# Query rows of an attention kernel turned by VectorE instead of TensorE, with the modulation moved into the weights

### What does this kernel compute?

```python
def _ada_ln(x, c, W_ss, b_ss):
    mu = jnp.mean(x, axis=-1, keepdims=True)
    var = jnp.mean((x - mu) ** 2, axis=-1, keepdims=True)
    h = (x - mu) / jnp.sqrt(var + EPS)
    ss = jax.nn.silu(c) @ W_ss + b_ss
    scale, bias = jnp.split(ss, 2, axis=-1)
    return (1.0 + scale)[:, None, :] * h + bias[:, None, :]

xq = _ada_ln(x_q, t_vec, Wss_q, bss_q)
xkv = _ada_ln(x_kv, t_vec, Wss_kv, bss_kv)
q = (xq @ Wq + bq).reshape(B, Lq, nh, dh)
kv = (xkv @ Wkv + bkv).reshape(B, Lkv, 2, nh, dh)
k, v = kv[:, :, 0], kv[:, :, 1]
scores = jnp.einsum('bqhd,bkhd->bhqk', q, k) / jnp.sqrt(jnp.float32(dh))
attn = jax.nn.softmax(scores, axis=-1)
out = jnp.einsum('bhqk,bkhd->bqhd', attn, v).reshape(B, Lq, H)
return x_q + (out @ Wp + bp)
```

### Which lines change?

The main loop's rows are no longer turned by TensorE. Each block's normalised rows are loaded from DRAM by quarters (four transfers, in each of which the partitions of one quarter receive 128 columns of every row), and VectorE turns 32x32 squares of the whole 128x2048 tile in one instruction at t = 18 of a block's first unit. Contraction rows so come in another order, and the query weights, their modulation and the first block are laid out to match. The scale goes into the query weights and the shift into the query bias, once, in the prologue. In a block's first unit the projection of the last head group is cut into three parts (176, 168 and 168 columns) over 12 steps, in place of two halves over 8. The residual rows get two buffers, and the addition of the output bias to them moves from the first unit to the third. Block 1's rows now also go through DRAM.

```diff
--- before.py
+++ after.py
@@ -146,7 +147,7 @@
             acc2 = odd[0]
             on = part(8).rearrange("p (g q) -> p g q", g=NG)
             r_b = part(9).rearrange("p (g q) -> p g q", g=NG)
-            xy = part(10).rearrange("p (j f) -> p j f", j=TPB)
+            xy = [part(i).rearrange("p (j f) -> p j f", j=TPB) for i in (10, 13)]
             y_sb = part(11).rearrange("p (j f) -> p j f", j=TPB)
 
             wkv = arena[:, 0:2 * W].rearrange("p (t n) -> p t n", t=FT)
...
+
+            def v_job(s, j):
+                return v_before(s) + j + (1 if s == 1 and j >= 2 else 0)
 
 
 
             OUT_CUTS = (0, 176, 344, QB)
+
+            def q_parts(m):
+                return 3 if m == NG - 1 else 2
+
+            def q_cols(m, i):
+                return slice(OUT_CUTS[i], OUT_CUTS[i + 1]) if m == NG - 1 else halves_of(i)
+
+            def q_last(b, m):
+                return "q", b, m, q_parts(m) - 1
 
             def schedule():
                 jobs = []
@@ -267,12 +288,8 @@
                             if b > 0:
                                 jobs.append(("q", b, 3, 0))
                                 jobs.append(("l", u - 1))
-                                jobs.append(("q", b, 3, 1))
-                            if b + 1 < NB:
-                                jobs.append(("x", b + 1, 0))
+                                jobs.extend(("q", b, 3, i) for i in range(1, q_parts(3)))
                             jobs.append(("p", b))
-                            if b + 1 < NB:
-                                jobs.extend(("x", b + 1, f) for f in range(1, FT))
                             if b > 0:
                                 jobs.extend(("y", b - 1, 0, i) for i in range(2))
...
@@ -674,17 +691,17 @@
                         if c == KB - 1:
                             sp.dma_start(cin[c % 2][0:TAIL, 1, :], ctx2[NT * P:LKV, :]).then_inc(c_in[c % 2], 16)
 
-                    def load_x(b):
-
+                    def load_quarters(b):
+                        i, use = stage(b)
                         if b == 1:
-                            sp.wait_ge(t_ready, FT * (2 + 1))
-                        elif b >= 2:
-                            i, use = stage(b)
-                            sp.wait_ge(job_done, DONE["x", b - 1, FT - 1] + 1)
-                            sp.wait_ge(xs_out[i], 16 * (use + 1))
-                        src = x2 if b < 2 else h_dram
-                        sp.dma_start(xin[:, :, :], src[b * QB:(b + 1) * QB, :].rearrange("(j p) f -> p j f", p=P)
-                                     ).then_inc(x_in, 16)
+                            sp.wait_ge(h_ready, 3)
+                        else:
+                            sp.wait_ge(turned, b - 1)
+                        sp.wait_ge(xs_out[i], 16 * (use + 1))
+                        for r in range(HG):
+                            src = h_dram[b * QB:(b + 1) * QB, r * P:(r + 1) * P]
+                            sp.dma_start(xin[rows_of(r), :, :].rearrange("p j f -> p (j f)").rearrange("p (k f) -> p k f", f=P),
+                                         src.rearrange("(k p) f -> p k f", p=DH)).then_inc(x_in, 16)
...
@@ -797,13 +814,10 @@
                                          src.broadcast_to([DH, groups, QB])).then_inc(r_in, 16)
 
                     def load_xy(b):
-                        if b == NB - 1:
-                            sp.wait_ge(job_done, DONE["x", b, FT - 1] + 1)
-                        elif b > 0:
-                            sp.wait_ge(y_added, TPB * b)
-                        dst = xin if b == NB - 1 else xy
-                        sp.dma_start(dst[:, :, :], x2[b * QB:(b + 1) * QB, :].rearrange("(j p) f -> p j f", p=P)
-                                     ).then_inc(xl_in if b == NB - 1 else xy_in, 16)
+                        if b > 1:
+                            sp.wait_ge(y_added, TPB * (b - 1))
+                        sp.dma_start(xy[b % 2][:, :, :], x2[b * QB:(b + 1) * QB, :].rearrange("(j p) f -> p j f", p=P)
+                                     ).then_inc(xy_in, 16)
...
+                    sp.dma_start(xin[:, :, :], x2[0:QB, :].rearrange("(j p) f -> p j f", p=P)).then_inc(x_in, 16)
+                    for r in range(HG):
+                        sp.dma_start(wq[rows_of(r), :, :], Wq[r * P:(r + 1) * P, :].rearrange("(t p) n -> p t n", p=DH)
+                                     ).then_inc(wq_in, 16)
...
@@ -900,12 +916,12 @@
                             if more:
                                 load_kv(u + 1, 2)
                             load_tail(u)
-                            if g == 0 and b + 2 < NB:
-                                load_x(b + 2)
+                            if g == 1:
+                                load_xy(b)
+                            if g == 1 and b + 2 < NB:
+                                load_quarters(b + 2)
                             if g > 0 and b > 0:
                                 store_y(b - 1, g)
-                            if g == 0 and b == NB - 1:
-                                load_xy(b)
...
@@ -976,9 +995,18 @@
                                                   ident[:, 0:P:DH], start=True, stop=True)
                         mm.then_inc(v_done, 1)
 
+                    def query_bias():
+                        pe.wait_ge(wq_in, 16 * HG)
+                        pe.wait_ge(v_taken, BIAS_JOB - 1)
+                        for m in range(NG):
+                            for k in range(FT):
+                                mm = nc.tensor.matmul(bank[:, 5 + 2 * (BIAS_JOB % 2), m:m + 1], wq[:, k, m * P:(m + 1) * P],
+                                                      mod[:, 0, FT + k:FT + k + 1], start=(k == 0), stop=(k == FT - 1))
+                        mm.then_inc(v_done, 1)
+
                     def transposes(s):
                         kind, c = SEQ[s]
-                        src = xin if kind == "x" else cin[c % 2]
+                        src = o_all if kind == "x" else cin[c % 2]
                         pe.wait_ge(h_ready, s + 1)
                         for f in range(FT):
...
@@ -1111,12 +1141,15 @@
 
                     def project_queries(u, b, m, half, k):
                         job = ("q", b, m, half)
+                        cols = q_cols(m, half)
                         if k == 0:
                             free(job)
+                        if k == 0 and m == 0 and half == 0:
+                            pe.wait_ge(turned, b)
                         for c in range(HG):
                             col = m * P + c * DH
-                            mm = nc.tensor.matmul(bank[rows_of(c), side_bank(u), halves_of(half)], wq[:, k, col:col + DH],
-                                                  xt[:, k, halves_of(half)], start=(k == 0), stop=(k == FT - 1),
+                            mm = nc.tensor.matmul(bank[rows_of(c), side_bank(u), cols], wq[:, k, col:col + DH],
+                                                  xt[:, k, cols], start=(k == 0), stop=(k == FT - 1),
                                                   skip_group_check=True)
                         if k == FT - 1:
                             mm.then_inc(job_done, 1)
@@ -1131,17 +1164,6 @@
                                                   skip_group_check=True)
                         if half == 1:
                             mm.then_inc(job_done, 1)
-
-                    def turn_queries(u, b, f):
-                        free(("x", b, f))
-                        if f == 0 and b == 1:
-                            pe.wait_ge(x_ready, 1)
-                        if f == 0 and b > 1:
-                            pe.wait_ge(x_in, 16 * (b + 1))
-                        for j in range(TPB):
-                            mm = nc.tensor.transpose(bank[:, side_bank(u), j * P:(j + 1) * P],
-                                                     xin[:, j, f * P:(f + 1) * P], ident[:, :])
-                        mm.then_inc(job_done, 1)
 
                     def tail_scores(u, b):
 
@@ -1182,9 +1204,9 @@
                                 output(u, b - 1, 0, 0, t - 16)
                             if 20 <= t < 24:
                                 output(u, b - 1, 0, 1, t - 20)
-                        if b + 1 < NB and t in (11, 13, 14, 15):
-                            turn_queries(u, b + 1, max(t - 12, 0))
-                        if t == 12:
+                        if b > 0 and 11 <= t < 15:
+                            project_queries(u, b, 3, 2, t - 11)
+                        if t == 15:
                             tail_scores(u, b)
...
                                                  bias=mod[:, w, FT + f:FT + f + 1]).then_inc(xt_ready, 1)
+
+                    def scale_queries():
+                        act.wait_ge(v_done, BIAS_JOB + 1)
+                        for k in range(FT):
+                            i = nc.scalar.activation(wq[:, k, :], wq[:, k, :], ACT.Copy, scale=mod[:, 0, k:k + 1])
+                        i.then_inc(wq_scaled, 1)
 
```

(137 more changed lines are left out.)

40 lines of the change are left out of this document (15 added, 25 removed).

### What does the profiler show before the change?

The page is one execution under the profiler, slowest core; times in us unless marked ns, Lnnn a source line. Parts: engine busy times, 40 slices in busy tenths (PEclk is TensorE's granted clock), DMA queues, the critical chain, the costliest instruction groups (busy, mean ns, idle before and its releaser), DMA issues.

```text
span 2156.9 us, 55918 instructions
## 1 busy us (share of the span) xinstructions
PE 2131.2 (99%) x24890; PEld 609.6 (28%) x24890; DVE 1922.7 (89%) x1185; ACT 1816.1 (84%) x1940; POOL 17.3 (1%) x28
## 2 busy tenths in 40 slices
PE   7999999999999999999999999999999999999998
PEld 3444322222222222222222222222222222222222
DVE  2435799999999999999999999999999999999998
ACT  1212799999999999999999999999999999999995
POOL 0001000000000000000000000000000000000000
PEclk9999999999999999999999999999999999999999
DMA  8445522233222522233223432233222322243221
GB/s 289 154 149 185 158 83 67 77 92 117 71 81 72 137 70 77 62 103 110 82 70 98 112 83 70 77 95 110 70 82 89 95 76 82 70 111 89 77 54 51
DMA packets 189060, 210.22 MB, mean 97 GB/s; under 512 B 17287, under 2 KB 120463, under 8 KB 188813
## 3 DMA queue, kind: packets, MB, share of 16 engines
q1 hardware_dynamic: 187228, 206.06, 32.7%
q10 hardware_dynamic: 1584, 0.53, 0.1%
HBM read 169.33 MB, written 37.22 MB: 96 GB/s over the span
## 4 chain that ended last, share of the span: by engine, by line
PE 98%; DVE 1%; issue 0%; DMA 0%; ACT 0%; POOL 0%; SPq 0%; DVEq 0%
PE bank L1089 40%; PE bank L1101 37%; PE bank L1167 5%; PE bank L1118 4%; PE bank L1007 4%; PE bank L1018 4%; PE bank L1129 1%; PE bank L1142 1%; PE bank L1225 1%; PE bank L987 1%; DVE stats L1442 0%; PE bank L1152 0%; DVE arena L1456 0%; DMA arena<-in_ctx_dram 0%; PE bank L968 0%
## 5 line engine op out<-in xcount | busy, mean ns | idle before, releaser
L1338 ACT ACTIVATE arena<-bank,shift 128x1024 f32<-128x1024 f32 x1600 | 1692.4, 1114 | 133.9 <-PE bank L1089 131.9
L1650 DVE TENSOR_TENSOR arena<-arena 128x2048 f32<-128x2048 f32 x736 | 1653.6, 2287 | 83.5 <-ACT arena L1338 79.4
L1089 PE MATMUL bank<-qs,ks 32*64 32x512 f32 x12800 | 918.6, 613 | 1.1 <-ACT arena L1297 0.7
L1101 PE MATMUL bank<-arena,vg 128*32 128x512 f32 x6400 | 852.3, 605 | 1.2 <-ACT arena L1338 1.2
L1089 PEld LDWEIGHTS bank<-qs,ks 32*64 32x64 f32 x12800 | 205.2, 129 | 371.7 <-ACT arena L1338 226.7
L1101 PEld LDWEIGHTS bank<-arena,vg 128*32 128x32 f32 x6400 | 125.9, 108 | 650.5 <-ACT arena L1338 649.7
L1167 PE MATMUL bank<-wp,arena 128*32 128x168 f32 (+2 forms) x2464 | 153.6, 321 | 0.0
L1118 PE MATMUL bank<-xt,wq 128*32 128x256 f32 x1792 | 137.7, 379 | 0.0
L1167 PEld LDWEIGHTS bank<-wp,arena 128*32 128x32 f32 x2464 | 80.1, 110 | 184.3 <-issue 163.7
L1297 ACT ACTIVATE arena<-bank,bk_c 128x512 f32<-128x512 f32 (+1 forms) x28 | 18.0, 642 | 131.6 <-PE bank L1007 131.6
L1118 PEld LDWEIGHTS bank<-xt,wq 128*32 128x32 f32 x1792 | 58.2, 110 | 134.1 <-issue 118.2
(11 more groups left out here) (88 smaller groups left out, 414.8 us busy)
## 6 DMA issues: line engine op xcount, KB each, us to landing
ks<-k_full SPq DMA_DIRECT2D x160, 320.0 KB, 3.1
vg<-v_full SPq DMA_DIRECT2D x160, 320.0 KB, 3.8
p_b<-p_tails SPq DMA_DIRECT2D x128, 128.0 KB, 4.1
arena<-in_x_dram SPq DMA_DIRECT2D x13, 1024.0 KB, 8.0
q_full<-qs SPq DMA_DIRECT2D x32, 256.0 KB, 2.0
out_dram<-arena SPq DMA_DIRECT2D x32, 256.0 KB, 2.1
arena<-l_recip SPq DMA_DIRECT2D x28, 256.0 KB, 5.7
k_full<-arena SPq DMA_DIRECT2D x6, 1024.0 KB, 4.4
```

The costliest lines, as they stand in the source:

```text
L1089: mm = nc.tensor.matmul(bank[out, 2 * (i % RING) + h % 2, :], ks[rows_of(h), keys], qs[rows_of(h), g, :], start=True, stop=True)
L1101: mm = nc.tensor.matmul(bank[rows_of(h), o_bank(u), :], vg[:, t, rows_of(h)], pt[t % PR][:, h, :], start=(t == 0), stop=False, skip_group_ ...
L1338: nc.scalar.activation(pt[t % PR][:, 2 * pair:2 * pair + 2, :], bank[:, first:first + 2, :], ACT.Exp, scale=SCALE, bias=shift[:, g:g + 1]) ...
L1650: nc.vector.tensor_tensor(a[:, :, :], (pt[t - 1] if k <= 2 else a)[:, :, :], pt[t % PR][:, :, :], ALU.add).then_inc(p_added, 1)
```

### How fast was the old version?

| | before |
|---|---|
| median time, us | 2159.76 |
| time of the profiled execution, us | 2158.64 |
| its span, us | 2156.9 |
| PE busy, us (share) | 2131.2 (99%) |
| DVE busy, us (share) | 1922.7 (89%) |
| ACT busy, us (share) | 1816.1 (84%) |
| POOL busy, us (share) | 17.3 (1%) |
| granted TensorE clock | 0.999 |
| chain that ended last | PE 98%, DVE 1% |

### Faster or slower?

Run time stayed within half a per cent, down by 0.27%.

The changed kernel takes 2154.31 us (median of 10 runs, 2151.83 to 2155.66) against 2160.52 us before (median of 10, 2157.0 to 2162.18). The ratio is 0.9973, with a 95% interval of 0.9965 to 0.9982: faster by 0.27%, some 6 us, where 13 us were forecast.

The account below looks back on a forecast made before the run. The prediction took TensorE to bound the main loop (98% of the span). About 15 us saved there, less 3 us for the prologue, made 12 us net: 2147 us, range 2139 to 2158 us.

Parts of the forecast that it names:

- block 1's detour through DRAM: Prologue: block 1's rows, now also going through DRAM, should land before the ring asks for them; no cost put down.
- The query bias: Prologue: 16 one-column matmuls and a scaling of the query weights, put at 3 us on TensorE's path.
- The main loop: First units of blocks 1 to 6: twelve steps fall from 30.4 to 28.1 us, 14 us; with block 0 about 15 us.
- block 0: First unit: loses its transposes alone, at most 2.6 us, more likely 1.5 us with ScalarE then nearly bounding the step.
- VectorE's lag: First units: VectorE falls further behind TensorE, about 6 us at the worst; later units catch up, no stall of ScalarE expected.
- the ring's cover: Main loop: the ring of five tiles covers some 9 us of VectorE falling behind.
- The pass itself: First unit: one more 128x2048 VectorE pass, taken to last as long as the same tile's bias addition, 2.29 us.
- the way to the other side: Transposing pass twice as long or more; ScalarE and TensorE wait 3 us or more a block: about 2166 us; slower: 0.09.

### Why was the prediction wrong?

The direction was right and the size was not: 2147 us were forecast and 2154.31 us measured, a gain of 6 us in place of 13. The main cause is one wait at the start of the main loop, which with the half clock behind it cost 7.1 us. The prediction had thought of this danger for one store only, and dismissed it. With that wait alone split, so that ScalarE waits for each staging slot when it first writes it, the kernel took 2145.17 us.

- **The step that failed.** The prediction said that "block 1's detour through DRAM should land before the ring asks for it", and put nothing down for it. The late store is not block 1's own but block 7's. The change stages seven blocks in place of six and shifts their slots, so that block 7's rows come last, and their store stands in an in-order queue behind the last stores of keys and values. It was issued at 236.51 us and landed 6.1 us later, while ScalarE asked for it at 238.1 us. ScalarE stood for 4.56 us and TensorE for 3.6 us, and TensorE came back at a granted clock of 0.50, 1.2 GHz, which lasted until 249.8 us. Unit 0 took 64.03 us, and 56.94 us with the wait split: 7.1 us lost, of which none was in the forecast.
- **The query bias was mis-sized.** 3 us were put down for the prologue, for sixteen one-column matmuls and the scaling of the weights. The matmuls alone took 3.49 us, and in the profiled execution the clock fell to half behind them, for another 1.70 us. With the 0.3 us by which that execution was already late, the first exponential came 5.5 us later. With 4 of the 16 left they took 0.81 us and the clock stayed up. One kernel that had all 16 also kept its clock, so the 1.7 us come in some executions only, and what brings the clock down there stays open.
- **The main loop was right, and a little small.** 15 us were forecast from the lengths of steps in the old trace (2.63 us with four transposes, 2.48 us with a 256-column part, 2.34 us with a 168-column part). Measured: first units of blocks 1 to 6 from 62.5 to 60.16 us, 2.33 us each where 2.3 had been worked out, 14.0 us in all; block 7's 0.8 us, which the prediction had left out; and 2.0 us in block 0 once the wait is out of the way, against 1.5. That makes 16.7 us. Block 7 also tells the parts of the change apart. It never had transposes, so its 0.76 us are put down to the cut of the query projection into three parts, and the other 1.57 us of each 2.33 to the turning; no run made the one without the other.
- **VectorE's lag was harmless, but not for the reason given.** The prediction took the lag at its worst as 6 us and the ring's cover as 9 us, which leaves 3 us of room. The lag was about right: at the end of block 2's first unit VectorE finished the last addition at 772.69 us, 6.65 us behind ScalarE's last exponential at 766.04 us. The cover was mis-sized. VectorE adds tiles 0 and 1 of a unit in one pass, so the ring of five tiles covers only the time from the end of step 1 (770.80 us) to the start of step 5 of the next unit (777.99 us), 7.2 us. VectorE's pass there ended at about 777.2 us. So 0.7 us of room was left, not 3. ScalarE never waited for VectorE in the changed kernel, but with the transposing pass made twice the kernel took 2165.47 us, 11 us more, and ScalarE waited 15.8 us for VectorE in 12 places. The pass itself was taken as 2.29 us and measured 2.30 us. A transpose twice as slow would have made this kernel slower than the one before (2160.52 us), and that was the way to the other side that the prediction named.
- **Overlooked: the load of the reciprocals.** In the first unit of a block VectorE divides by reciprocals that are loaded from DRAM. All the 2.3 us that the change saves lie ahead of the point where TensorE needs the divided rows, so that load has less time. VectorE waited 7.9 us for it in all before and 11.4 us after. In the changed kernel the longest wait, 1.96 us, cost nothing; in the kernels with the split wait, waits of 2.37 and 2.42 us cost 0.2 us each and one of 3.89 us cost 1.7 us. No run moved that load.

The sum that the traces bear out: -16.7 us in the steps of the main loop, +7.1 us for the wait and the half clock behind it, +5.5 us in the prologue, -4.1 us in all, in executions whose spans differ by 4.4 us. The medians differ by 6.2 us; runs of one kernel lie up to 5 us apart. That the kernel with the split wait came within 2 us of the 2147 us forecast is in part luck: its profiled execution had no half clock near 22 us, so its prologue was only 2.1 us longer than before in spite of the sixteen matmuls and the half clock behind them.

### What carries over to other kernels?

When a change lengthens or reorders a chain of staged stores, find the last of them in the queue, add what stands ahead of it there and its landing time, and compare that with the first instruction that waits for it: a wait for all slots at once is as late as the latest slot. Price a stall of the bounding engine with what follows it: here 4.6 us of waiting cost 7.1 us. And when work moves to an engine that runs just behind the bounding one, "no wait in the trace" tells that it fits, not by how much. Doubling the moved work measures the room: here a second pass of 2.3 us cost 1.6 us at the tight place, so 0.7 us was left.

### What did the runs show of the hardware?

A matmul with one moving column is not free: sixteen of them, each with a fresh 128x128 float32 weight tile, took 3.49 us, 0.22 us each, and four took 0.81 us. The records of the weight loads there run back to back for 3.54 us, so weight loading seems to set their price. The granted clock of TensorE fell to half for 3.4 us behind such a row in the midst of the prologue, although the records show TensorE busy throughout; the kernel before has no such fall at that place. It came in two of three executions with sixteen matmuls and not in the one with four. VectorE's transpose of a 128x2048 float32 tile by 32x32 squares, written with a stride into another tile, took 2.30 us, no more than an addition of two tiles of that size.
